# Two row halves for the maxima and scores of a three-layer transformer block, and two sets of query and key stacks

## What was changed

`QS` gets a second copy and `KZ` becomes `KS`, two copies without the zero rows; layer l uses copy l % 2. A group of heads g lies wholly in the upper or the lower 64 partitions (g % 2), and the products of maxima and scores are matmuls over these 64 rows. The causal mask is added by two matmuls over 64 rows instead of one over 128. The heads are laid out anew, with one transfer of maxima per unit instead of two. A stack waits for the last score of the layer before the last one. The start loads the additive rows of both copies, and the zeroing of `KZ` falls away. The scheduler keeps a time for each half of the rows, and may start a product in one half while one runs in the other. `HID`, `UM` and `YN` are two tiles wide instead of four.

```diff
--- before.py
+++ after.py
@@ -55,6 +55,22 @@
 MAX_ROWS = (0, NC_ROWS)
 ALIBI_ROW = 2 * NC_ROWS
 MASK_ROW = ALIBI_ROW + 6
+
+
+def half(g):
+
+    return g % 2
+
+
+def places(g):
+
+    return slice(g // 2 * 4, g // 2 * 4 + 4)
+
+
+ROWS_HEADS = np.array([4 * (2 * q + e) + j for e in range(2) for q in range(G // 2) for j in range(4)])
+ROWS = [(h, d) for e in range(2) for d in range(HD) for h in ROWS_HEADS[e * H // 2:(e + 1) * H // 2]]
+ROW_FEATURE = np.array([h * HD + d for h, d in ROWS])
+ROW_HEAD = np.array([h for h, _ in ROWS])
...
@@ -339,7 +349,7 @@
             _, _, _, _, j, a, lo, hi = s
             n = hi - lo
             ps = {("d", ("stack", l, c)) for c in chunks_over(l, (position(l, a), 1)) + chunks_over(l, (lo // P, n // P))}
-            ps = sorted(ps) + [("v", ("zero", e)) for e in range(2)] + [("d", ("load", f"{k}{e}")) for e in range(2) for k in ("keys", "rows")]
+            ps = sorted(ps) + [("d", ("load", f"{k}{l % 2}{e}")) for e in range(2) for k in ("keys", "rows")]
             if part == 1:
                 ps.append(("d", ("turn", l, u - 1, g)))
             tail = is_ffn(l) and hi == (position(l, a) // 2 + 1) * 2 * P
@@ -351,7 +361,7 @@
         back = [("t", s) for s in last_scores(l, u - 1, g)] if part == 1 else []
         step(("turn", l, u, g), ("t", 0.06 * na, [("g", split)]),
              ("v", 0.07 + 0.07 * na, [("d", ("turn",) + two)] if two else []),
-             ("d", ISSUE_US * 2, back))
+             ("d", ISSUE_US, back))
...
-        free = [("t", s) for s in last_scores(l - 1, len(UNITS[l - 1]) - 1, G - 1)] if l else []
-        step(("stack", l, c), ("d", ISSUE_US * (6 if l and c == 0 else 4),
+        free = [("t", s) for s in last_scores(l - 2, len(UNITS[l - 2]) - 1, G - 1)] if l >= 2 else []
+        step(("stack", l, c), ("d", ISSUE_US * (6 if l >= 2 and c == 0 else 4),
                                [("d", ("p_store", l, c, w)) for w in range(2)] + free))
...
+def halves(name):
+
+    return half(name[3]) if name[0] in ("max", "score") else None
...
+    half_free = [0.0, 0.0]
...
+            if e == "t":
+                top = max(can, key=way.get)
+                if halves(top[1]) is None or half_free[halves(top[1])] > now + 1e-9:
+                    can = [op for op in can if all(half_free[h] <= now + 1e-9 for h in ((0, 1) if halves(op[1]) is None
+                                                                                      else (halves(op[1]),)))]
+                    if halves(top[1]) is None and top not in can or not can:
+                        continue
...
             free_at[e] = now + load_us + ops[op][0]
+            if e == "t":
+                for h in ((0, 1) if halves(op[1]) is None else (halves(op[1]),)):
+                    half_free[h] = free_at[e]
+                running.append((free_at[e], None))
+                free_at[e] = free_at[e] if halves(op[1]) is None else now + PE_ISSUE
             running += [(now + load_us + length(op), op), (free_at[e], None)]
...
-        negmask = sb("negmask", [P, P], BF16)
+        rowsel = sb("rowsel", [P, 2, P], BF16)
+        negrows = sb("negrows", [P, 2, P], BF16)
         headsum = sb("headsum", [P, H], FP32)
 
 
-        QS = sb("QS", [P, H // 2, S], BF16)
-        KZ = sb("KZ", [P, 2, H // 2, S], BF16)
+        QS = sb("QS", [P, 2, H // 2, S], BF16)
+        KS = sb("KS", [P, 2, H // 2, S], BF16)
...
-        HID = sb("HID", [P, 12, BANK], FP32)
+        HID = sb("HID", [P, 12, MOST * P], FP32)
         AOT = sb("AOT", [P, BANK], FP32)
-        UM = sb("UM", [P, 4, D], FP32)
-        YN = sb("YN", [P, 4, D], FP32)
+        UM = sb("UM", [P, MOST, D], FP32)
+        YN = sb("YN", [P, MOST, D], FP32)
...
                         _, l, u, g, j, a, lo, hi = s
-                        h = 4 * g + j
-                        if not stacks_seen:
-                            pe_waits.wait_ge("v_zero", sm, 2)
-                            for e in range(2):
-                                pe_waits.wait_ge(f"d_keys{e}", sm, 16)
-                                pe_waits.wait_ge(f"d_rows{e}", sm, 16)
+                        pe_waits.wait_ge("g_draw", sm, 1)
+                        for e in range(2):
+                            pe_waits.wait_ge(f"d_keys{l % 2}{e}", sm, 16)
+                            pe_waits.wait_ge(f"d_rows{l % 2}{e}", sm, 16)
...
-                        last = pe.matmul(to[:, 0:hi - lo], QS[:, h // 2, a * P:(a + 1) * P], KZ[:, h % 2, h // 2, lo:hi],
-                                         start=True, stop=not tail)
-                        if tail:
-                            last = pe.matmul(to[:, at - lo:at - lo + P], identb[:, :], negmask[:, :], start=False, stop=True)
+                        last = pe.matmul(to[:, 0:hi - lo], QS[rows_of(g), l % 2, place(g, j), a * P:(a + 1) * P],
+                                         KS[rows_of(g), l % 2, place(g, j), lo:hi], start=True, stop=not tail)
+                        for k in range(2 * tail):
+                            last = pe.matmul(to[:, at - lo:at - lo + P], rowsel[rows_of(g), k, :], negrows[rows_of(g), k, :],
+                                             start=False, stop=(k == 1))
                         last.then_inc(sm["t_ring"], 1)
...
                         for k in range(many):
-                            h = 4 * g + j + k
-                            last = pe.matmul(to[:, k * n * P:(k + 1) * n * P], KZ[:, h % 2, h // 2, kt * P:(kt + 1) * P],
-                                             QS[:, h // 2, lo * P:(lo + n) * P], start=True, stop=True)
+                            last = pe.matmul(to[:, k * n * P:(k + 1) * n * P],
+                                             KS[rows_of(g), l % 2, place(g, j + k), kt * P:(kt + 1) * P],
+                                             QS[rows_of(g), l % 2, place(g, j + k), lo * P:(lo + n) * P], start=True, stop=True)
...
-                    elif s[0] == "zero":
-
-                        e = s[1]
-                        dve.memset(KZ[HROWS * (1 - e):HROWS * (2 - e), e, :, :].bitcast(I32), 0).then_inc(sm["v_zero"], 1)
...
-                        if l:
-                            sp.wait_ge(sm["t_scores"], latest("t", last_scores(l - 1, len(UNITS[l - 1]) - 1, G - 1)))
+                        if l >= 2:
+                            sp.wait_ge(sm["t_scores"], latest("t", last_scores(l - 2, len(UNITS[l - 2]) - 1, G - 1)))
                         for e in range(2):
                             at = HROWS * e
-                            if l and c == 0:
-                                sp.dma_start(QS[at + EXTRA:at + HROWS, :, :],
-                                             query_rows[l].rearrange("r (m e) t -> e r m t", e=2)[e]).then_inc(done, 16)
+                            if l >= 2 and c == 0:
+                                sp.dma_start(QS[at + EXTRA:at + HROWS, l % 2, :, :],
+                                             query_rows[l].rearrange("r (e m) t -> e r m t", e=2)[e]).then_inc(done, 16)
                             for w in (1, 0):
                                 lo, n = made(l, c, w)
-                                to = KZ[:, e, :, lo * P:(lo + n) * P] if w else QS[:, :, lo * P:(lo + n) * P]
-                                sp.dma_start(to[at:at + EXTRA],
+                                to = (QS, KS)[w]
+                                sp.dma_start(to[at:at + EXTRA, l % 2, :, lo * P:(lo + n) * P],
                                              SCR[l, c, w][e].rearrange("s (d m) t -> (s d) m t", d=HD)).then_inc(done, 16)
...
-                        for e in range(2):
-                            at = HROWS * e + EXTRA + MAX_ROWS[max_rows(l, u)[0]]
-                            sp.dma_start(QS[at:at + rows, 2 * g:2 * g + 2, a0 * P:(a0 + na) * P],
-                                         CTS[e:4 * rows:2, i % 2, 0:na * P]).then_inc(sm[f"d_max{i % 2}"], 16)
+                        at = HROWS * half(g) + EXTRA + MAX_ROWS[max_rows(l, u)[0]]
+                        sp.dma_start(QS[at:at + rows, l % 2, places(g), a0 * P:(a0 + na) * P],
+                                     CTS[0:4 * rows, i % 2, 0:na * P]).then_inc(sm[f"d_max{i % 2}"], 16)
```

More of the change, by code:

```diff
@@ L101, in additive_rows @@
                 query[2, MASK_ROW + i, :, i * P:(i + 1) * P] = 1.0
[L102 to L108, removed]
+    return key, query[:, :, ROWS_HEADS, :]
 def columns(parts):
@@ L138 @@
 OUT_CHUNKS = [(l, c) for l in range(LAYERS) for c in range(len(DONE[l]))]
+MOST = max(DONE[l][c][1] for l, c in EXPERT_CHUNKS)
 PREP_CHUNKS = [(l, c) for l in range(LAYERS) for c in range(len(PREP[l]))]
@@ L248 @@
 LEVEL_UPS = (UPS1, UPS2, UPS3)
-LOADS = ["x0", "vectors", "w_early"] + [f"x{c}" for c in range(1, len(PREP[0]))] + ["heads", "keys0", "keys1", "rows0",
-         "rows1", "w_late"]
+LOADS = ["x0", "vectors", "w_early"] + [f"x{c}" for c in range(1, len(PREP[0]))] + ["heads", "keys00", "keys01", "rows00",
+         "rows01", "w_late", "keys10", "keys11", "rows10", "rows11"]
 URGENCY = {'m_up': 5.2,
```

(46 more changed lines are left out.)

## The computation

```python
H, HD = 16, 8
def attention(x, Wq, Wk, Wv, Wo):            # layer 1; 4 key heads, each used by 4 query heads
    attn = einsum('bhqd,bhkd->bhqk', q, k) * HD ** -0.5 + slopes * (key_pos - query_pos)
    return einsum('bhqk,bhkd->bhqd', softmax(attn), v) @ Wo
def ffn(x, ...):                              # layers 0 and 2
    q, k = rms(heads(h @ wq.T)), rms(heads(h @ wk.T))
    attn = softmax(where(causal, q @ k.T * HD ** -0.5, -inf))
    x = x + (attn @ v) @ wo.T                 # first 32 features of the addend are zero
    xf = rms(x)
    wts = top2_of_4(softmax(xf @ gate_w.T))
    return x + sum(wts[e] * expert[e](xf) for e in range(4))
x = x + 0.5 * ffn(layernorm(x)); x = x + attention(layernorm(x)); x = x + 0.5 * ffn(layernorm(x))
```

## Baseline

| | before |
|---|---|
| median of 3 runs | 656.81 us |
| profiled execution, its time | 656.85 us |
| span of its slowest core (core 2) | 655.1 us |
| granted TensorE clock, die 0 / die 1 (median of cores) | 0.933 / 0.938 |
| busy: PE / DVE / ACT / POOL | 569.1 / 460.8 / 387.3 / 139.6 us |
| weight loads (PEld) | 308.5 us |
| HBM read / written | 13.58 / 8.91 MB |
| exponentials, 128x512 each (L941) | 496, of 604 ns |
| reductions for the maxima (L1062) | 544, 448 of them over 512 columns and 96 over 256; mean 632 ns |
| mask matmuls, 128x128 each (L770) | 192 |

### Profiler output for the unedited kernel

One profiled execution on the slowest core, in us unless ns is written; L12 is line 12 of the kernel. 1 busy time (PEld: TensorE's weight loads), 2 busy tenths in 40 slices (PEclk: granted clock), 3 DMA queues, 4 the chain that ended last, 5 costly groups with the idle time before them and its releaser, 6 DMA issues.

```text
span 655.1 us, 12310 instructions; the slowest of 8 cores (650.4 to 655.1 us)
## 1 busy us (share of the span) xinstructions
PE 569.1 (87%) x4616; PEld 308.5 (47%) x4616; DVE 460.8 (70%) x1124; ACT 387.3 (59%) x717; POOL 139.6 (21%) x375
## 2 busy tenths in 40 slices
PE   1659869999999986879999999999998389999865
PEld 1535435665555554643332334444553245666544
DVE  7219949978886724798889989998831298685352
ACT  1424636687488592406876587667888055859521
POOL 3425413212122313112101000103041134221100
PEclk9668979999999997898999999999999599999976
DMA  8365620000000229322300000000032912200000
GB/s 159 118 101 103 118 31 3 3 3 2 3 1 2 51 31 141 74 30 49 50 2 2 3 2 1 3 3 2 2 71 32 125 27 39 39 3 2 11 0 9
DMA packets 37908, 23.72 MB, mean 36 GB/s; under 512 B 6760, under 2 KB 36696, under 8 KB 37720
## 3 DMA queue, kind: packets, MB, share of 16 engines
q1 hardware_dynamic: 37848, 22.92, 20.2%
HBM read 13.58 MB, written 8.91 MB: 34 GB/s over the span
## 4 chain that ended last, share of the span: by engine, by line
PE 68%; DVE 17%; DMA 4%; ACT 4%; POOL 3%; issue 2%; SPq 2%; POOLq 0%; DVEq 0%; ACTq 0%
PE PS L810 18%; PE PS L790 17%; PE PS L767 12%; DVE NM L1062 10%; PE PS L913 8%; PE PS L745 3%; PE PS L922 3%; DMA QS<-CTS 2%; DMA QS<-scratch_parts 2%; PE PS L833 2%; PE PS L770 1%; DVE KZ L1048 1%; DVE WS L1280 1%; PE PS L853 1%; SPq L1424 1%
## 5 line engine op out<-in xcount | busy, mean ns | idle before, releaser
L1062 DVE TENSOR_REDUCE NM<-PS 128x1 f32<-128x512 f32 (+1 forms) x544 | 313.1, 632 | 45.4 <-PE PS L770 28.8
L941 ACT ACTIVATE EXPS<-PS 128x512 f32<-128x512 f32 x496 | 267.9, 604 | 101.8 <-PE PS L790 98.9
L790 PE MATMUL PS<-QS,KZ 128*128 128x256 bf16 (+2 forms) x992 | 190.9, 276 | 11.1 <-DMA QS<-CTS 8.2
L767 PE MATMUL PS<-KZ,QS 128*128 128x512 bf16 (+1 forms) x544 | 181.6, 371 | 16.5 <-DMA QS<-scratch_parts 11.0
L810 PE MATMUL PS<-EXPS,V 128*32 128x256 f32 (+2 forms) x1984 | 156.2, 393 | 0.1
L790 PEld LDWEIGHTS PS<-QS,KZ 128*128 128x128 bf16 x992 | 77.6, 98 | 114.7 <-DVE NM L1062 29.3
L767 PEld LDWEIGHTS PS<-KZ,QS 128*128 128x128 bf16 x544 | 52.9, 100 | 71.0 <-DVE NM L1062 25.8
L913 PE MATMUL PS<-HID,W 128*128 128x256 f32 x228 | 64.0, 424 | 8.9 <-ACT HID L1026 4.8
L810 PEld LDWEIGHTS PS<-EXPS,V 128*32 128x32 f32 x1984 | 41.1, 109 | 53.7 <-issue 46.2
L1338 POOL CAST CT<-NM 128x8 bf16<-128x8 f32 (+2 forms) x44 | 8.4, 192 | 216.7 <-DVE NM L1073 117.1
L913 PEld LDWEIGHTS PS<-HID,W 128*128 128x128 f32 x228 | 44.5, 208 | 21.5 <-issue 4.9
(11 more groups left out here) (116 smaller groups left out, 478.9 us busy)
## 6 DMA issues: line engine op xcount, KB each, us to landing
KZ<-scratch_parts SPq DMA_DIRECT2D x16, 192.0 KB, 4.6
scratch_parts<-PARTS SPq DMA_DIRECT2D x30, 96.0 KB, 2.3
QS<-scratch_parts SPq DMA_DIRECT2D x14, 192.0 KB, 5.9
scratch_parts<-PARTS SPq DMA_DIRECT2D x36, 64.0 KB, 2.1
W<-weights SPq DMA_DIRECT2D x1, 2050.0 KB, 14.4
QS<-query_rows SPq DMA_DIRECT2D x6, 256.0 KB, 9.0
KZ<-scratch_parts SPq DMA_DIRECT2D x4, 384.0 KB, 8.6
scratch_parts<-PARTS SPq DMA_DIRECT2D x6, 192.0 KB, 3.0
```

The costliest lines, as they stand in the source:

```text
L767: last = pe.matmul(to[:, 0:hi - lo], QS[:, h // 2, a * P:(a + 1) * P], KZ[:, h % 2, h // 2, lo:hi], start=True, stop=not tail)
L790: last = pe.matmul(to[:, k * n * P:(k + 1) * n * P], KZ[:, h % 2, h // 2, kt * P:(kt + 1) * P], QS[:, h // 2, lo * P:(lo + n) * P], start= ...
L941: act.activation(exps(l, u, g, kt)[:, j:j + many, :], ring_bank(s, many * n).rearrange("p (j n) -> p j n", j=many), ACT.Exp).then_inc(sm[" ...
L1062: dve.tensor_reduce(NM[:, i % 2, (lo - k0 * P) // BANK, a - a0, j:j + 1], ring_bank(s, hi - lo), AXX, ALU.max, negate=True).then_inc(sm["v ...
```

## A guess before measuring

TensorE was taken to bound the long stretches inside the layers, VectorE after the change. From 656.8 us, 42 us for overlapped products and 16 us for layer changes and start gave about 599 us, range 562 to 636.

## Measured

Run time went up by 2.4%.

| | before | after |
|---|---|---|
| median | 657.77 us (4 runs, 656.28 to 671.92) | 673.64 us (4 runs, 668.19 to 677.83) |
| ratio of after to before, 95% interval | | 1.0244 [1.0137, 1.0351] |
| profiled execution: span of the slowest core (core 2 in both) | 655.1 us | 669.3 us |
| granted TensorE clock, die 0 / die 1 | 0.933 / 0.938 | 0.899 / 0.898 |

The change made the kernel 2.4% slower, with an interval from 1.4% to 3.5%; the forecast was 599 us. The profiled execution of after took 671.03 us. Ratios compare undisturbed executions only, as in some executions, like that of 671.92 us, the cores of one die show a lower clock and need some per cent longer.

What follows compares the result with a forecast made beforehand.

Steps and rivals of the forecast that it cites:

- TensorE sets the pace in the long stretches: Inside the layers, 100 to 150 and 400 to 450 us: TensorE busy all 50 us, VectorE 42.5 and 46.4 us.
- Products in different halves overlap, for 60% of the columns in the full stretches, 58 us: Scores of one group and maxima of the next run side by side for 60% of some 195 us of saturated products.
- About 58 us less on TensorE: Saturated stretches: 195 x 0.6 / 2, the overlapped columns, taken as about 58 us less TensorE time.
- The doubled masks cost up to 10 us: Causal mask as two matmuls: up to 10 us more on TensorE where they are unpaired.
- VectorE becomes the limit, so 42 us of 58 remain: Saturated stretches: VectorE then limits the saving; with waits for reductions, 42 us of gain is counted.
- The room that the forecast gave VectorE: VectorE leaves 4 to 8 us in each 50 us stretch, about 80 over some 400 saturated us.
- 16 us from the second set of stacks and the start: Both layer changes and the start: no zeroing of keys, no stack wait for the last score; 16 us together.
- The transfer of 12.55 us at 506.5 us: At a layer change: this transfer can start earlier, as the new layer's stack no longer waits for the last score.
- The other side: 64-row products do not overlap; mask adds 10 us, scheduler's order some more, against 8 us boundary gain: 664 us; slower 0.08.

## Review

### Why the prediction was wrong

**The cause.** TensorE won 58.6 us by running products side by side and gave it all back, to a lower clock and to pauses wherever the shape of the tiles changes. On the slowest core, 274 more changes of tile shape (744 against 470) at 0.098 us are 27 us; the doubled mask matmuls are 10 us of columns; and the lower clock added 36 us of column time (61.5 against 25.2 us). The sum, -58.6 + 27 + 10 + 36, is +14 us, and the span of that core grew by 14.2 us, from 655.1 to 669.3. It closes because the columns under way shrank by just what three of the terms say (-58.6 + 10 + 36), the pauses grew by 28 us, and the rest of TensorE's time hardly moved:

| TensorE, core 2, the whole span | before | after |
|---|---|---|
| columns under way | 468.1 us | 456.3 us |
| pauses of up to 0.16 us at a change of shape | 41.9 us | 70.0 us |
| all else: other pauses, waits, start and end | 145.1 us | 143.0 us |

That each part would come back in full if it alone were taken away is not shown. The price of a change of shape has a run of its own: with the kernel before altered only so that its maxima used their 64 rows, it took 754.74 us, 15% more than before, and the distance between the same matmuls went from 0.22 to 0.32 us at the full clock. The weight load of a matmul, which had started up to 0.11 us ahead of it, then started with it.

**TensorE sets the pace in the long stretches.** This held in layer 0, where VectorE had 42.5 us of work in 50 and TensorE was full in both kernels. From 400 to 450 us, in layer 1, VectorE did 46.4 us of work in 50 before and 46.1 after; TensorE's 4 us of new slack brought nothing there.

**Products in different halves overlap, for 60% of the columns in the full stretches, 58 us.** Right in mechanism. The 58.6 us in the whole run come near in part by luck: 15.6 us of them passed at the half clock, where a column takes twice as long. Counted at the full clock two products shared 50.8 us. That is twice 50.8 us out of 232 us of columns of products and masks over 64 rows, so 44% of them ran in pairs. With the scheduler of before on the changed kernel, and only the heads placed so that neighbouring products lie in different halves, the time fell from 742.98 to 676.47 us; some 30 us of that are columns side by side, the rest goes with the clock.

**"About 58 us less on TensorE."** This is the step that failed. The forecast took the 58 us of columns saved for 58 us of TensorE's time saved, with nothing for boundaries between unlike shapes and nothing for the clock. In their place the runs showed 27 us of pauses and 36 us of half clock. The forecast had seen that 512 columns take 0.21 us whatever the step, and looked at no boundary between unlike shapes, though the kernel before had 470 of them, at the values, with a median gap of 0.10 us. Before, maxima, scores, masks, transposes, projections and experts were all 128x128; as 64x128, the products part from all the rest.

**The doubled masks cost up to 10 us.** Their columns are 10.2 us more, as counted; no run took them away alone.

**The clock was not in the sum at all.** By the mean clock of core 2 the time at the lower level was (1 - 0.928) x 655.1 / 0.5 = 94 us before and (1 - 0.890) x 669.3 / 0.5 = 147 us after. At the lower level 512 columns are 0.43 us apart, at the full one 0.22 us. The Trainium skill, page "TensorE: Matmul & The Clock Gate", Part 1, gives 426.7 ns at 1.2 GHz and 215.7 ns at 2.4 GHz for that; both agree with these traces.

What lowers the clock is shown in one respect. With the order of steps the same and 687 changes of shape in either trace, the clock was 0.80 to 0.84 where few products ran side by side and 0.88 to 0.90 where many did. With the changed kernel's own order and its 744 changes, moving the heads so that 44 instead of 51 us of columns ran side by side lowered it: 0.84 to 0.87 by core, where the changed kernel has 0.89 to 0.91. So 64-row products that find no partner go with a lower clock, and changes of shape alone do not explain it. By what means is open. It was not simply idle time: with the old scheduler and few products side by side, TensorE was busy 50.00 of 50 us at 0.50. Nor is the number of rows in use shown to be it: adding 544 full-row matmuls to that kernel left the mean clock at 0.783 to 0.862, but added changes of shape too. In the kernel before with only its maxima over 64 rows it was 0.87 to 0.89, against 0.93 to 0.94 without that.

**VectorE becomes the limit, so 42 us of 58 remain.** In layer 0 it never came to that: TensorE was busy 49.6 of 50 us from 100 to 150 us. In layer 1 VectorE was near its limit already before, with 46.4 of 50 us. The room that the forecast gave VectorE was also added up wrongly: 4 to 8 us in each 50, over 400 us, are 32 to 64 us and not 80.

**16 us from the second set of stacks and the start.** About right in size: with a single set, the changed kernel took 688.5 us instead of 673.6; the start was not tested alone. The transfer of 12.55 us at 506.5 us, which fills the stacks of layer 2 and which I expected earlier, hardly moved. The chain of after has

```profile
503.67 12.20 DMA QS<-scratch_parts
```

so the gain was in layer 1, whose first product starts at 244.4 us on core 2 instead of 269.6; with a single set it starts at 262.6 us.

**The other side.** The forecast's way to 664 us was that nothing overlaps. The time is near that size, the reason is not: 50.8 us of columns did overlap. That the new order of steps costs the time fell as well: the changed kernel with the old order and with neighbours in different halves took 676.47 us, about as much as the 673.64 us with the new.

### What to carry to other kernels

Smaller matmul tiles that run side by side save column time, but each change of tile shape in the order costs a gap, here 0.10 us at the full clock or half a 512-column product. Count the neighbours of unlike shape before and after, and read the granted clock; a schedule that gathers pairs into long runs should keep more of the saving, though no run here tried one. Where products cannot be paired, keep the zero rows: the kernel with the full 128 rows was the fastest of all eight measured, and leaving them out of its maxima alone cost 15%.

### What was not expected of the hardware

- A matmul starts 0.093 to 0.098 us late when its tile shape differs from the one before, against 0.003 us when both are 128x128 in the kernel before (medians at the full clock). Its weight load then starts with it, and not ahead of it.
- The granted clock stayed at 0.50 from 100 to 150 us, in which TensorE was busy all the time (64-row products, few side by side). The kernel before, also busy all 50 us, had 1.00.
- The same instructions in the same order took 742.98 or 676.47 us, by which half of the rows the heads lay in. Their clock differed too, 0.80 to 0.84 against 0.88 to 0.90.
